# Order of the output products, the powers and the sums in the tail of a transformer layer, and of one score bank at its start

## The edit

The powers for 1/sqrt of the two halves are taken apart, in the order 4, 3 (layer norm numbers), and half 0's normalising comes before half 1's variance. The sums x1 go from VectorE to ScalarE as an activation with a bias, which GpSimd makes (`left`). Each output product is cut into a high part (two matmuls a block) and a low part; in the end the high part of pair 6 comes between and behind the transposes of pair 7. GpSimd takes five of the six low parts of h, VectorE one. Transposes of half 1 stand behind gate and up of half 0, and the warming products are 18, 4, 0 and 3. On TensorE alone, bank ("st", 0, 4) stands in front of ("m", 1, 0).

```diff
 WARM_UP = 21
 WARM_BETWEEN = {(0, 1): 1, (0, 2): 1, (0, 3): 1, (1, 0): 2, (1, 1): 1, (1, 2): 1, (1, 3): 1}
-KEEP_WARM = (20, 4, 1)
-POOL_H = 4
+KEEP_WARM = (18, 4, 0, 3)
+H_LOW_DVE = 4
+H_LOW_POOL = [n for n in range(2 * HB) if n != H_LOW_DVE]
 K_BUFS = 3
...
     + [("st", 0, 1), ("s", 1, 2)] + misc_items(("v", 0, 1)) + [("st", 0, 2), ("s", 1, 3)] + misc_items(("v", 0, 0))
     + [("st", 0, 3), ("s", 1, 4)] + misc_items(("v", 0, 2), ("m", 1, 0)) + [("st", 0, 4)] + misc_items(("v", 0, 3))
 )
+SECOND_ROW = misc_items(("m", 1, 0))
+at_row, at_slot = START.index(SECOND_ROW[0]), START.index(("st", 0, 4))
+assert at_slot == at_row + 1
+START_PE = START[:at_row] + [START[at_slot]] + SECOND_ROW + START[at_slot + 1:]
 START_DVE = (
     misc_items(("x", 0, 0), ("x", 1, 0), ("kd", 0, 0), ("kd", 0, 1)) + [("copy_k", 0, 0), ("copy_q", 0, 0)]
...
 LAST_SLOTS = [("slot", LAST, j) for j in range(1, NS)]
 OWN = {("st", HEADS - 4, i): ("stats", i) for i in range(BLOCKS)} | {("st", HEADS - 3, 0): ("moments", 0)}
 OWN_CENTRE = ("st", HEADS - 3, 2)
-LAST_OUT = (misc_items(("o", PAIRS - 1, 0), ("o", PAIRS - 1, 1))
-            + [("y", PAIRS - 2, 0), ("y", PAIRS - 1, 0), ("y", PAIRS - 1, 1)])
+HALVES = range(0, 2), range(2, 4)
+LAST_OUT = (misc_items(("o", PAIRS - 1, 0)) + [("yh", PAIRS - 2, HALVES[0])] + misc_items(("o", PAIRS - 1, 1))
+            + [("yh", PAIRS - 2, HALVES[1]), ("yl", PAIRS - 2, range(BLOCKS))]
+            + [(part, PAIRS - 1, half) for half in HALVES for part in ("yh", "yl")])
 END = LAST_SCORES + misc_items(("o", PAIRS - 2, 0)) + LAST_SLOTS + LAST_OUT
 END_DVE = LAST_SCORES + LAST_SLOTS + misc_items(("o", PAIRS - 2, 0)) + LAST_OUT
...
         if h >= 1 and j >= 1:
             items.append(("pv", h - 1, j - 1))
         if (h, j - 2) in at and at[h, j - 2][0] == "o":
-            items.append(("y", at[h, j - 2][1], 0))
+            items += [(part, at[h, j - 2][1], range(BLOCKS)) for part in ("yh", "yl")]
     return items + END
 ITEMS = schedule()
 MISC = [i[1:] for i in ITEMS if i[0] == "misc"]
+ITEMS_PE = START_PE + ITEMS[len(START):]
 ITEMS_DVE = START_DVE + ITEMS[len(START):-len(END)] + END_DVE
 LOW_ORDER = [i[1:] for i in ITEMS_DVE if i[0] == "misc" and i[1] != "m" and i[1:] not in STAGED]
...
         own_mv = sb("own_mv", [P, BLOCKS, 2], F32)
         own_var, twice_cov, half_var, shift, bias = (
             sb(n, [P, BLOCKS], F32) for n in ("own_var", "twice_cov", "half_var", "shift", "bias"))
+        left = sb("left", [P, BLOCKS], F32)
         x1T_hi = sb("x1T_hi", [P, 2, TOK], F16)
         x1T_lo = sb("x1T_lo", [P, 2, TOK], F16)
         silu_f = sb("silu_f", [P, 2, HB, TOK], F32)
...
             sem(n) for n in ("own_stats_done", "own_moments_done", "own_centred", "own_var_made"))
         cov_done, half_var_done, shift_done, u_done, bias_made, z_centred = (
             sem(n) for n in ("cov_done", "half_var_done", "shift_done", "u_done", "bias_made", "z_centred"))
+        mean_left = sem("mean_left")
         xn_done = sem("xn_done")
         misc_filled, misc_hi, misc_lo, m_by_dve = (
...
                     if j == NS - 2 and i < 2 and todo[n + 1][1] >= 2 or j == NS - 1 and n == len(todo) - 1:
                         last.then_inc(pv_done, 2)
-            def output(u, half):
-                pe.wait_ge(misc_lo, lo_count(misc_at("o", u, half)))
+            def output_high(u, blocks):
+                pe.wait_ge(misc_hi, misc_at("o", u, blocks[0] // 2 if u == PAIRS - 1 else 0) + 1)
                 pe.wait_ge(w_out_lo, u // 2 + 1)
                 if u == 0:
                     wait_misc_out(same_bank(len(FIRST_BANKS), 5))
-                for i in range(2 * half, 2 * half + 2) if u == PAIRS - 1 else range(BLOCKS):
-                    o, cols = y_ps[:, i * P:(i + 1) * P], slice(i * P, (i + 1) * P)
-                    mm(o, oT_hi[:, u % 2, cols], w_hi[:, 3, u, :], start=(u == 0 and i == 0), stop=False,
-                       skip_group_check=True)
-                    mm(o, oT_hi[:, u % 2, cols], w_lo[:, 3, u, :], start=False, stop=False, skip_group_check=True)
-                    last = mm(o, oT_lo[:, u % 2, cols], w_hi[:, 3, u, :], start=False, stop=(u == PAIRS - 1),
-                              skip_group_check=True)
+                for i in blocks:
+                    o, part = y_ps[:, i * P:(i + 1) * P], oT_hi[:, u % 2, i * P:(i + 1) * P]
+                    mm(o, part, w_hi[:, 3, u, :], start=(u == 0 and i == 0), stop=False, skip_group_check=True)
+                    mm(o, part, w_lo[:, 3, u, :], start=False, stop=False, skip_group_check=True)
+            def output_low(u, blocks):
+                pe.wait_ge(misc_lo, lo_count(misc_at("o", u, blocks[0] // 2 if u == PAIRS - 1 else 0)))
+                for i in blocks:
+                    last = mm(y_ps[:, i * P:(i + 1) * P], oT_lo[:, u % 2, i * P:(i + 1) * P], w_hi[:, 3, u, :],
+                              start=False, stop=(u == PAIRS - 1), skip_group_check=True)
                 last.then_inc(y_done, 1)
...
             for _ in range(WARM_UP):
                 mm(s_ps[:, 0, :], zeros[:, 0:P], zeros[:, :], start=True, stop=True)
-            for item in ITEMS:
+            for item in ITEMS_PE:
                 if item[0] == "misc":
                     misc(*item[1:])
                 elif item[0] == "s":
...
                     values(*item[1:])
                 elif item[0] == "slot":
                     last_slot(*item[1:])
-                elif item[0] == "y":
-                    output(*item[1:])
+                elif item[0] == "yh":
+                    output_high(*item[1:])
+                elif item[0] == "yl":
+                    output_low(*item[1:])
             def x1_transposes(m):
                 pe.wait_ge(act_normed[m], 1)
...
                     pe.wait_ge(h_hi_done, n + 1)
                     for c in range(2):
                         mm(z_tok(m)[c], h_hi[:, m, hb, c * P:(c + 1) * P], wf, start=(hb == 0), stop=False)
-                    if n < POOL_H:
-                        pe.wait_ge(h_lo_by_pool, n + 1)
+                    if n == H_LOW_DVE:
+                        pe.wait_ge(h_lo_by_dve, 1)
                     else:
-                        pe.wait_ge(h_lo_by_dve, n + 1 - POOL_H)
+                        pe.wait_ge(h_lo_by_pool, H_LOW_POOL.index(n) + 1)
                     for c in range(2):
                         last = mm(z_tok(m)[c], h_lo[:, m, hb, c * P:(c + 1) * P], wf, start=False, stop=(hb == HB - 1))
                 last.then_inc(z_ready, 1)
...
             def keep_warm(n):
                 for _ in range(n):
-                    mm(st_ps[:, 0, :], zeros[:, 0:P], zeros[:, :], start=True, stop=True)
+                    mm(o_ps[:, :], zeros[:, 0:P], zeros[:, :], start=True, stop=True)
             pe.wait_ge(f_cast, 3)
             for m in range(2):
-                keep_warm(KEEP_WARM[m])
+                keep_warm(KEEP_WARM[2 * m])
                 x1_transposes(m)
-            keep_warm(KEEP_WARM[2])
-            for m in range(2):
+                keep_warm(KEEP_WARM[2 * m + 1])
                 for hb in range(HB):
                     gate_up(m, hb)
             down(0)
...
                 nc.scalar.activation(x1n[:, 2 * m, :], u_sum[:, 2 * m, :], ACT.Identity, bias=bias[:, m:m + 1],
                                      scale=rstd[:, 4 + m, 0:1]).then_inc(act_normed[m], 1)
+            def x1_whole(i):
+                act.wait_ge(mean_left, 1)
+                nc.scalar.activation(x1[:, i, :], u_sum[:, i, :], ACT.Identity, bias=left[:, i:i + 1]
+                                     ).then_inc(x1_done, 1)
             def z_minus(m):
                 act.wait_ge(aggr_done[6 + m], 1)
...
                 nc.scalar.copy(h_hi[:, m, hb, :], h_f[:, m, hb, :]).then_inc(h_hi_done, 1)
             x1_norm(0)
+            x1T_high(0)
+            silu(0, 0)
             x1_norm(1)
-            x1T_high(0)
-            x1T_high(1)
-            silu(0, 0)
             silu(0, 1)
             silu(0, 2)
-            h_high(0, 0)
-            silu(1, 0)
-            silu(1, 1)
-            h_high(0, 1)
-            silu(1, 2)
-            h_high(0, 2)
+            x1T_high(1)
+            for hb in range(HB):
+                h_high(0, hb)
+            for hb in range(HB):
+                silu(1, hb)
             for hb in range(HB):
                 h_high(1, hb)
+            for i in range(BLOCKS):
+                x1_whole(i)
             z_minus(0)
             z_minus(1)
...
             def x1_norm(m):
-                dve.wait_ge(rstd_done[3 if m == 0 else 5], 1)
+                dve.wait_ge(rstd_done[4 + m], 1)
                 dve.wait_ge(u_done, m + 1)
                 ts(bias[:, m:m + 1], shift[:, 2 * m:2 * m + 1], rstd[:, 4 + m, 0:1], -1.0, ALU.mult, ALU.mult
                    ).then_inc(bias_made, 1)
                 ts(x1n[:, 2 * m + 1, :], u_sum[:, 2 * m + 1, :], shift[:, 2 * m + 1:2 * m + 2], rstd[:, 4 + m, 1:2],
```

(31 more changed lines are left out.)

## The computation

```python
def reference(x, wq, wk, wv, wo, w_gate, w_up, w_down):
    # x (4, 1024, 128); 16 heads of 64; hidden 384
    x = x + _layernorm(attn(_layernorm(x), wq, wk, wv, wo))   # causal, scores / 8, softmax, concat @ wo.T
    x = x + _layernorm(ffn(_layernorm(x), w_gate, w_up, w_down))
    return x

def ffn(x, w_gate, w_up, w_down):                             # integer weights / 127
    h = silu(x @ (w_gate / 127).T) * (x @ (w_up / 127).T)
    return h @ (w_down / 127).T
```

## The kernel as it stood

| | |
|---|---|
| time, median of 3 runs | 158.25 us (158.06 to 158.9) |
| the profiled execution's own time | 158.21 us |
| its span (slowest core, 3) | 156.4 us |
| spans of the eight cores | 155.2 to 156.4 us |
| busy: TensorE, VectorE, ScalarE, GpSimd | 91%, 86%, 79%, 73% |
| granted TensorE clock, mean of each core | 0.984 to 0.990 |

### Profiler output for the unedited kernel

The page is one execution under the profiler, slowest core; times in us unless marked ns, Lnnn a source line. Parts: engine busy times, 40 slices in busy tenths (PEclk is TensorE's granted clock), DMA queues, the critical chain, the costliest instruction groups (busy, mean ns, idle before and its releaser), DMA issues.

```text
span 156.4 us, 5334 instructions; the slowest of 8 cores (155.2 to 156.4 us)
## 1 busy us (share of the span) xinstructions
PE 141.9 (91%) x1971; PEld 104.8 (67%) x1971; DVE 134.9 (86%) x362; ACT 123.1 (79%) x267; POOL 114.8 (73%) x167
## 2 busy tenths in 40 slices
PE   6979898899998999999999989999999999996940
PEld 2343465487767887886788777878877888752720
DVE  2788999998899898899889798979899866979883
ACT  3148889888998979996999799979979999522751
POOL 0468999999979997997899899957877962024162
PEclk9999999999999999999999999999999999999995
DMA  3889659798659753960492078007800000000001
GB/s 101 206 197 189 153 142 209 168 218 193 113 192 209 165 113 74 213 148 11 105 211 61 4 168 199 8 4 167 195 15 0 4 4 4 0 0 0 6 0 67
DMA packets 12858, 16.57 MB, mean 106 GB/s; under 512 B 1760, under 2 KB 8416, under 8 KB 12832
## 3 DMA queue, kind: packets, MB, share of 16 engines
q1 hardware_dynamic: 12688, 16.16, 45.5%
q10 hardware_dynamic: 144, 0.07, 0.2%
HBM read 5.60 MB, written 0.26 MB: 37 GB/s over the span
## 4 chain that ended last, share of the span: by engine, by line
PE 55%; DVE 18%; ACT 10%; issue 7%; POOL 5%; DMA 3%; POOLq 0%; DVEq 0%; ACTq 0%
PE st_ps L730 8%; PE st_ps L732 6%; PE s_ps L702 5%; PE o_ps L766 4%; PE o_ps L762 4%; PE o_ps L763 4%; DVE part_max L1096 4%; PE s_ps L704 3%; ACT p_hi L938 3%; POOL p_lo L1335 3%; DMA x_sb<-xk 3%; PE misc_ps L599 2%; PE misc_ps L600 2%; PE misc_ps L602 2%; DVE bst L1008 2%
## 5 line engine op out<-in xcount | busy, mean ns | idle before, releaser
L1335 POOL TENSOR_TENSOR p_lo<-p_f,p_hi 128x448 f16<-128x448 f32 (+1 forms) x73 | 77.1, 1075 | 11.3 <-ACT p_hi L938 11.0
L1096 DVE TENSOR_REDUCE part_max<-s_ps 128x1 f32<-128x512 f32 (+1 forms) x80 | 53.9, 684 | 0.7
L935 ACT ACTIVATE p_f<-st_ps 128x448 f32<-128x448 f32 (+1 forms) x80 | 46.5, 581 | 8.7 <-PE st_ps L733 8.3
L938 ACT ACTIVATE p_hi<-st_ps 128x448 f16<-128x448 f32 (+1 forms) x80 | 46.8, 584 | 0.0
L730 PE MATMUL st_ps<-qs_all,ks_all 128*128 128x512 f16 (+7 forms) x128 | 32.9, 285 | 1.4 <-DVE qs_all L1056 0.7
L763 PE MATMUL o_ps<-v_ext,p_hi 128*128 128x64 f16 x300 | 33.0, 193 | 0.0
L762 PE MATMUL o_ps<-v_ext,p_hi 128*128 128x65 f16 x300 | 32.9, 192 | 0.0
L766 PE MATMUL o_ps<-v_ext,p_lo 128*128 128x65 f16 x300 | 29.9, 194 | 0.0
L732 PE MATMUL st_ps<-qs_all,ks_all 65*128 65x448 f16 (+6 forms) x112 | 29.1, 273 | 0.0
L762 PEld LDWEIGHTS o_ps<-v_ext,p_hi 128*128 128x128 f16 x300 | 27.9, 98 | 1.6
L763 PEld LDWEIGHTS o_ps<-v_ext,p_hi 128*128 128x128 f16 x300 | 26.1, 97 | 2.4
(11 more groups left out here) (220 smaller groups left out, 336.5 us busy)
## 6 DMA issues: line engine op xcount, KB each, us to landing
ks_all<-k_hi SPq DMA_DIRECT2D x14, 256.0 KB, 3.3
qs_all<-q_hi SPq DMA_DIRECT2D x14, 192.0 KB, 3.3
ks_all<-k_lo SPq DMA_DIRECT2D x14, 128.0 KB, 3.2
qs_all<-aux_q SPq DMA_DIRECT2D x3, 384.0 KB, 5.6
qs_all<-q_hi SPq DMA_DIRECT2D x14, 64.0 KB, 2.8
qs_all<-q_lo SPq DMA_DIRECT2D x14, 64.0 KB, 2.2
ks_all<-aux_k SPq DMA_DIRECT2D x3, 256.0 KB, 6.2
x_sb<-xk SPq DMA_DIRECT2D x2, 256.0 KB, 4.2
```

Of the source, the lines that this page charges most:

```text
L935: nc.scalar.activation(p_f[:, j, 0:SLOT_WIDTH[j]], scored, ACT.Exp)
L938: nc.scalar.activation(slot_part(p_hi, h, j), scored, ACT.Exp).then_inc(exp_done, 1)
L1096: nc.vector.tensor_reduce(part_max[:, h % 2, cols], s_ps[:, n % 2, 0:len(parts) * keys].rearrange("p (i k) -> p i k", k=keys), AX_X, ALU.m ...
L1335: gp.tensor_tensor(slot_part(p_lo, h, j), p_f[:, j, 0:SLOT_WIDTH[j]], slot_part(p_hi, h, j), ALU.subtract).then_inc(lo_done["pool"], 1)
```

## Timing with the edit

Faster: a run takes 0.83% less time than it did.

The changed kernel took 157.19 us (median of 4 runs, 157.1 to 159.89) beside 158.3 us before; the ratio is 0.9917, with a 95% interval from 0.989 to 0.9943, which is 1.31 us (0.90 to 1.74). Rows of a run are those of its slowest core.

The account below looks back on a forecast made before the run. The prediction took ScalarE as the limit at the start and a serial chain across engines in the tail; 0.0 - 0.4 - 0.9 = -1.3 us, from 158.25 to 157.0 us, between 156.2 and 157.8.

Parts of the forecast that it names:

- Nothing at the start: Start, head 0's last bank: ScalarE is the limit and keeps its order, so an earlier bank only fills a TensorE hole; 0.0 us.
- Eight output products moved into holes: Tail, before VectorE's statistics: eight of 24 output products move into earlier holes, 0.48 us of work, counted as 0.4 us saved.
- The powers apart bring half 0 forward by a good 1 us: Tail, half 0's bias: without the joint power of 1.02 us, half 0 and its gate and up start a good 1 us earlier.
- Most of that microsecond is lost, since half 1's gate and up start where they did: Tail, half 1: it queues behind half 0, its power about 0.4 us later, its gate and up still near 146.8.
- One low part of h fewer on VectorE is worth 0.6 us, ScalarE's order 0.3: Tail, before the last statistics: one low part left on VectorE and copies less interleaved with SiLUs start them 0.9 us earlier.
- The sums x on ScalarE are free: Tail, ScalarE: the sums x run while it would otherwise wait; no size of their own in the sum.
- The clock that was feared for: Half 1's products: granted clock falls, twelve 0.11 us matmuls double, some 2 us added with down, giving 159.0; slower had chance 0.06.

## Review

### Why the prediction was right, and where its steps were not

The main cause of the measured gain, 1.31 us by the ratio and 1.17 by the stretches of the trace, is ScalarE's new order in the tail, in which half 0's copies of h come before half 1's SiLUs. Of the 0.87 us won between VectorE's first statistics of the tail and its last ones, behind down, 0.82 was lost when that order alone was put back in the changed kernel, and the kernel took 158.03 us, 0.34% less than before (0.2 to 0.48%), where the changed kernel took 0.83% less. A further 0.39 us is the output products; the last stretch gave 0.09 back.

What is shown is that the 0.87 us is lost without ScalarE's order, not that the order gives it alone. VectorE's new order, which brought half 0 forward, the move of the sums x to ScalarE and the place of half 1's transposes were not put back one by one, so their parts stay open. Nor are the losses shares of a sum: 0.82 for ScalarE's order, 0.22 for the fifth low part on GpSimd and 0.12 for the parted powers, each put back alone, add to more than 0.87.

- *Nothing at the start* (0.0 us): right. TensorE had the score bank that was moved forward 0.9 us earlier, measured from ScalarE's copy of head 1's row; ScalarE began the exponential of it 0.39 us behind that copy instead of 0.38, and from there to the end of the heads both kernels took 109.1 us.
- *Eight output products moved into holes* (0.4 us): right. VectorE's wait before the statistics fell from 0.77 to 0.38 us, and that part of the change alone gave 0.39 us in the trace, all of it kept behind.
- *The powers apart bring half 0 forward by a good 1 us*: the size was right, 0.98 us, and the cause wrong. With the powers joined again half 0's bias came only 0.12 us later. VectorE had put the variance of half 1, which needs the same power, in front of it. The prediction read the bias at 142.60, against sums that ended at 141.52, as a wait for GpSimd; only 0.22 us of it was one, and the other 0.86 was VectorE's own order.
- *Most of that microsecond is lost, since half 1's gate and up start where they did*: they did start there (9.08 us behind the first statistics, 9.07 before, with half 1's power 0.28 us and its bias 0.66 later), but the conclusion failed. Half 0's early arrival is what gives ScalarE and GpSimd something to do while half 1 is still on its way. In the changed kernel GpSimd had half 0's three low parts done 10.9 us behind the first statistics; before, it began the second of them there. In the kernel before, ScalarE had no hole to fill either: from its first SiLU at 146.09 to the end of its last copy at 150.01 no gap is over 0.05 us. That the new order would be of no use with half 0 late is argued from those rows and was not run.
- *One low part of h fewer on VectorE is worth 0.6 us, ScalarE's order 0.3*: the sum of 0.9 came out (0.87 measured) by luck, as neither share was right. With only the low part moved in the kernel before, the kernel took 158.53 us, no change: VectorE was free 0.63 us earlier, but GpSimd's fifth low part came so late that half 1's statistics moved by 0.08. With the low part alone put back in the changed kernel, the last statistics came 0.22 us later and the end 0.13. ScalarE's order, put at 0.3, cost 0.82 when it was put back. The step that failed is taking a busy time of VectorE, 1.25 us for two low parts, as its price on the path: 0.48 us of it was a wait for GpSimd (the second low part took 0.89, and 0.41 with GpSimd idle), and half 1's statistics hang on the last low part wherever it is done.
- *The sums x on ScalarE are free*: the trace agrees. They ran from 149.30 to 150.58, and ScalarE's next item, whose mean VectorE had ready at 150.51, began at 150.54. What VectorE gained by being rid of them was not measured by itself.
- The last power took 0.78 us instead of 0.70, and the last stretch gave 0.09 back; the prediction had nothing for that. It goes with the fifth low part on GpSimd: in the four kernels that have it the power took 0.78 on every core and the stretch was 1.95 us on nearly all, while in the four without it they were 0.70 and 1.86 on nearly all. With it, the power begins 0.13 us behind the start of VectorE's first result instead of 0.04 to 0.05; why that makes it longer was not tried.

The time, 157.19 us, lies 0.19 above the forecast of 157.0. That it lies so near is in part luck, as the term of 0.9 came out by two wrong shares. The clock that was feared for stayed: from 144 to 150 us, where gate and up of half 1 run, the granted clock was 1.00 (2.4 GHz) on all cores before and after, and half 1's matmuls followed each other by 0.11 us on the slowest core of each.

### What to carry to other kernels

When two halves run through a chain of engines, what an earlier first half is worth is not seen where the second half starts: look at which engines are idle while the second half is on its way, and whether their order of items lets them work on the first. An idle engine with its next item not ready and a later one ready (here ScalarE, 0.89 us, when half 0 was early and ScalarE's old order had been put back) is the sign. It may show only once the first half is early: in the kernel before there was no such hole. Before a wait is put down to a slow neighbour, read what the waiting engine itself did in between.

### What the runs showed of the hardware

A low part on VectorE (128x256, a subtraction of two operands in SBUF) took 0.41 us with GpSimd idle. Where it began during a GpSimd subtraction of the same kind (0.67 us), it ended 0.28 us behind the end of that one, within 0.01 on every core of all eight kernels, so its length was set by when it began: 0.44 us when it began 0.16 before that end, 0.69 at 0.41, and 0.89 at 0.60. The GpSimd subtraction that came next, where there was one at once, took 0.85 and ended 0.53 behind VectorE's. When the changed kernel shared the low parts as before, one extra GpSimd subtraction that nothing read made VectorE's second low part 0.48 us longer and the last statistics as much later, 13.92 us behind the first instead of 13.44. The times, 157.81 and 157.35 us, go the same way, though the intervals of their ratios overlap.

The Trainium skill, page "SBUF — State Buffer", section "Who interferes with whom", says that a VectorE instruction with two inputs in SBUF contends with a GpSimd instruction that reads SBUF, that the ports they share are an exclusive lock, and that the order of issue decides who waits. The traces agree in both directions: whichever came second ended a fixed time behind the end of the first, 0.28 us for VectorE and 0.53 us for GpSimd. So a list of such operations that the two engines share at the same time costs each of them more than its own part: up to 0.89 instead of 0.41 us for VectorE's, 0.85 instead of 0.67 for GpSimd's.
